# Graph kernel: first found tile chosen in its own step, and more tiles found by TensorE

## What was changed

The body of the loop grows from 8 to 12 steps, with one turn ahead of the loop (12 steps) where there were two (16). The lists `NP` give TensorE 354 tiles in layer 0 (346 before) and 316 in layer 1 (288 before); GpSimd gathers 1209 and 1247 tiles (1217 and 1275). In VectorE's step the first tile of a group is chosen in the group's own step, after `nodes` and ahead of `coefficients`; the third tile's block follows it. The choices of the group before stand ahead of `add`.

```diff
-EIGHT = 8
-LOOP = [2, FULL // EIGHT - 3]
-NP = [[2 if s < 8 or s >= FULL - 8 else [3, 3, 3, 2][s % 4] for s in range(FULL)], [3 if 8 <= s < FULL - 10 and s % 4 == 0 else 2 for s in range(FULL)]]
+TWELVE = 12
+LOOP = [1, FULL // TWELVE - 1]
+NP = [[2 if s < 8 or s >= FULL - 9 else [3, 3, 3, 3, 3, 2][s % 6] for s in range(FULL)], [3 - s % 2 if 8 <= s < FULL - 10 else 2 for s in range(FULL)]]
...
-                def found_rows(new, old, back):
-
-                    old_tiles = old.found_tiles(n)[-2:] if old else []
-                    new_tiles = new.found_tiles(n) if new else []
-                    for i in range(max(len(old_tiles), len(new_tiles), 1)):
-                        if i < len(new_tiles):
-                            block_rows(new, new_tiles[i])
-                        if i == 0 and back:
-                            add(back)
-                        if i < len(old_tiles):
-                            pick_rows(old, old_tiles[i])
-                        if 2 <= i < len(new_tiles):
-                            pick_rows(new, new_tiles[i - 2])
...
                 def step(gs):
-                    found_rows(gs[0], gs[1], gs[3])
-                    if n == 1 and gs[1]:
-                        scores(gs[1])
-                    if n == 1 and gs[0]:
-                        last_edges(gs[0])
-                    if gs[1]:
-                        nodes(gs[1])
-                    if n == 1 and gs[1]:
-                        coefficients(gs[1])
-                    if gs[1]:
-                        spread(gs[1])
+                    new, old, back = gs[0], gs[1], gs[3]
+                    tiles = new.found_tiles(n) if new else []
+                    left = old.found_tiles(n)[1:] if old else []
+                    for i in range(max(len(left), 2)):
+                        if i < min(len(tiles), 2):
+                            block_rows(new, tiles[i])
+                        if i < len(left):
+                            pick_rows(old, left[i])
+                        if i == 0 and back:
+                            add(back)
+                    if n == 1 and old:
+                        scores(old)
+                    if n == 1 and new:
+                        last_edges(new)
+                    if old:
+                        nodes(old)
+                    for tile in tiles[0:1]:
+                        pick_rows(new, tile)
+                    for tile in tiles[2:]:
+                        block_rows(new, tile)
+                    if n == 1 and old:
+                        coefficients(old)
+                    if old:
+                        spread(old)
```

More of the change, by code:

```diff
@@ L99, in in_loop @@
     if isinstance(i, int):
-        return count(i * EIGHT + r)
-    at = LOOP[0] * EIGHT + r
-    return count(at) + (i - LOOP[0]) * (count(at + EIGHT) - count(at))
+        return count(i * TWELVE + r)
+    at = LOOP[0] * TWELVE + r
+    return count(at) + (i - LOOP[0]) * (count(at + TWELVE) - count(at))
 class Group:
@@ L111, in __init__ @@
         self.q = r % 4
-        self.s = i * EIGHT + r
+        self.s = i * TWELVE + r
         self.tail = isinstance(self.s, int) and self.s == FULL
@@ L138, in of_loop @@
     def of_loop(self):
-        return self.s if isinstance(self.s, int) else LOOP[0] * EIGHT + self.r
+        return self.s if isinstance(self.s, int) else LOOP[0] * TWELVE + self.r
     def gathered_tiles(self, n):
@@ L173, in step @@
     def step(i, r):
-        body([Group(i, r - d, k) if not isinstance(i, int) or 0 <= i * EIGHT + r - d < NG else None for d in range(lag + 1)])
-    for t in range(LOOP[0] * EIGHT):
+        body([Group(i, r - d, k) if not isinstance(i, int) or 0 <= i * TWELVE + r - d < NG else None for d in range(lag + 1)])
+    for t in range(LOOP[0] * TWELVE):
         step(0, t)
@@ L179, in over_steps @@
     with eng.Fori(*LOOP) as i:
-        for u in range(EIGHT):
+        for u in range(TWELVE):
             step(i, u)
-    for t in range(LOOP[1] * EIGHT, NG + lag):
+    for t in range(LOOP[1] * TWELVE, NG + lag):
         step(0, t)
@@ L189, in all_steps @@
     for s in range(NG + lag):
-        if s == LOOP[0] * EIGHT:
+        if s == LOOP[0] * TWELVE:
             too_far = look(eng)
@@ L565, in one_pass @@
                     for s in range(NG):
-                        if s == LOOP[0] * EIGHT and isinstance(k, int):
+                        if s == LOOP[0] * TWELVE and isinstance(k, int):
                             too_far = look_beyond(pool)
```

## The program it belongs to

```python
h = jnp.maximum(_layernorm(x), 0.0)
x = x + _L0_gnn_ref(h, edge_index, edge_weight1, edge_attr_3, edge_attr_5, L0_gnn_W)   # src = h[edge_index[0]]; segment_sum
h = jnp.maximum(_layernorm(x), 0.0)
x = x + _L1_gnn_ref(h, ...)
# layer 1: x = h[src]; a = tanh(relu(x_hat . y_hat / sqrt(32))), msg = sum_b c_b (x @ W_b); segment_sum(a * msg); relu
```

## Baseline

| what | value |
|---|---|
| median of 3 runs (lowest to highest) | 3236.42 us (3236.01 to 3238.23) |
| the profiled execution: its time, its span | 3235.66 us, 3233.6 us |
| granted TensorE clock, mean | 0.986 |
| busy: TensorE, VectorE, ScalarE, GpSimd | 92%, 81%, 24%, 73% |
| gathers: L553, x2492 | mean 948 ns, idle before them 814.7 us |
| find: L625, x8876 matmuls | 1941.0 us busy, mean 372 ns |
| block: L946, x634 | mean 1079 ns |
| choice: L955 and L960, x634 each | mean 677 and 620 ns |
| spread: L1039, x522 | mean 1286 ns |

### One profiled run, no edit

How to read it: one execution, slowest core, us unless ns; L and a number is a source line. 1 busy time by engine, 2 the same in 40 slices (tenths; PEclk the granted TensorE clock), 3 DMA queues, 4 the chain that set the end, 5 groups by cost and what they waited for, 6 DMA issues and landing times.

```text
span 3233.6 us, 110560 instructions
## 1 busy us (share of the span) xinstructions
PE 2979.6 (92%) x44178; PEld 2643.7 (82%) x44178; DVE 2622.7 (81%) x4044; ACT 782.9 (24%) x1648; POOL 2372.2 (73%) x2497
## 2 busy tenths in 40 slices
PE   2999999999999999999799999999999999999997
PEld 2888888888888888888688888888888888888887
DVE  7777777777777777777678889898899899888886
ACT  1000000000000000000333343443443433434342
POOL 6777777777777777777477777777777777777773
PEclk9999999999999999999699999999999999999998
DMA  4111111111111111111232333333333333333331
GB/s 141 31 29 28 26 28 28 28 28 28 28 27 28 28 28 28 28 28 30 73 58 58 60 55 59 58 56 60 57 56 59 56 58 58 56 59 58 57 61 43
DMA packets 218759, 150.69 MB, mean 47 GB/s; under 512 B 122168, under 2 KB 199501, under 8 KB 218319
## 3 DMA queue, kind: packets, MB, share of 16 engines
q1 hardware_dynamic: 137999, 100.77, 12.4%
q0 software_dynamic: 79744, 40.99, 12.0%
q10 hardware_dynamic: 576, 2.40, 0.2%
HBM read 135.72 MB, written 8.22 MB: 45 GB/s over the span
## 4 chain that ended last, share of the span: by engine, by line
PE 29%; DVE 13%; issue 6%; DVEq 2%; ACT 2%; ACTq 0%
PE ps L625 18%; PE ps L651 7%; DVE room L1039 5%; DVE scratch L955 3%; DVEq L1052 2%; DVE blocks L946 2%; PE ps L682 1%; DVE coef L1020 1%; PE ps L638 1%; DVE squares L1047 1%; DVE aggT L1057 1%; PE ps L588 1%; ACT att L794 1%; ACT p_left L826 1%; PE ps L664 0%
## 5 line engine op out<-in xcount | busy, mean ns | idle before, releaser
L553 POOL DMA_INDIRECT xg<-h_table,idx x2492 | 2361.4, 948 | 814.7 <-issue 728.6
L625 PE MATMUL ps<-h,blocks 128*128 128x448 f32 x8876 | 1941.0, 372 | 175.7 <-DVE scratch L955 144.4
L625 PEld LDWEIGHTS ps<-h,blocks 128*128 128x128 f32 x8876 | 1630.1, 188 | 340.2 <-issue 200.5
L946 DVE TENSOR_TENSOR blocks<-scratch,ps 128x896 fp32r<-128x896 int16 x634 | 683.8, 1079 | 53.9 <-PE ps L625 53.9
L1039 DVE TENSOR_TENSOR room<-coef,ps 128x756 f32<-128x756 f32 (+1 forms) x522 | 649.5, 1286 | 17.0 <-issue 0.4
L819 ACT ACTIVATE p_left<-ps 32x168 f32<-32x168 f32 (+1 forms) x262 | 78.5, 300 | 1617.6 <-PE ps L682 1610.2
L682 PE MATMUL ps<-room,xg 128*32 128x56 f32 (+3 forms) x25008 | 428.0, 209 | 5.9 <-DVE room L1039 5.6
L955 DVE SCALAR_TENSOR_TENSOR scratch<-ramp_sb,scratch,ps 128x448 f32<-128x448 f32 x634 | 429.1, 677 | 5.3 <-issue 0.3
L682 PEld LDWEIGHTS ps<-room,xg 128*32 128x32 f32 x25008 | 368.0, 110 | 77.4 <-issue 66.9
L960 DVE TENSOR_REDUCE xg<-scratch 128x32 f32<-128x448 f32 x634 | 393.0, 620 | 23.8
L1057 DVE TENSOR_TENSOR aggT<-aggT,ps 64x128 f32 (+1 forms) x262 | 74.1, 283 | 346.4 <-PE ps L664 336.0
(11 more groups left out here) (102 smaller groups left out, 837.7 us busy)
## 6 DMA issues: line engine op xcount, KB each, us to landing
xg<-h_table,idx POOLq DMA_INDIRECT x2492
rows_b<-typ_short SPq DMA_DIRECT2D x130, 258.0 KB
scratch<-q_short SPq DMA_DIRECT2D x260, 96.0 KB, 3.3
rows_b<-dst_short SPq DMA_DIRECT2D x130, 126.0 KB
coef<-in_edge_dram SPq DMA_DIRECT2D x130, 54.0 KB
att_tab<-p_table SPq DMA_DIRECT2D x393, 8.1 KB
p_table<-room SPq DMA_DIRECT2D x8, 297.0 KB, 3.7
X<-in_x_dram SPq DMA_DIRECT2D x7, 224.0 KB, 4.1
```

The costliest lines, as they stand in the source:

```text
L553: pool.indirect_dma_start(xg[:, g.q, t - g.s * J, :], None, h_table[n], bass.IndirectOffsetOnAxis(ap=idx[:, t:t + 1], axis=0)).then_inc(L. ...
L625: last = pe.matmul(found_ps[b], blocks[:, b, c, :], h_2[:, a, c], start=(c == 0 and a == 0), stop=(c == NCH - 1 and a == 1))
L946: dve.tensor_tensor(blocks[:, b], q_b[:, g.b, i, :].unsqueeze(1).broadcast_to([P, NCH, P]), block_ps.unsqueeze(2).broadcast_to([P, NCH, P] ...
```

## Timing with the edit

Run time went down by 1.1%.

The changed kernel takes 3202.07 us (median of 4 runs, 3200.61 to 3204.17) against 3237.32 us (3236.01 to 3238.57) in the same comparison: 35.3 us less, ratio 0.9892 with a 95% interval of 0.9875 to 0.9909. That is faster by about twice what was forecast, and inside the range.

What follows compares the result with a forecast made beforehand. GpSimd's gathers were taken to pace layer 0, with TensorE and VectorE nearly full in layer 1. Gains of about 10 us in layer 0 and some 5 to 10 in layer 1 gave 3220 us, range 3194 to 3248.

Steps and rivals of the forecast that it cites:

- The ceiling of 45 us from 36 gathers fewer: Both layers: 8 gathers fewer in layer 0 and 28 in layer 1, at 1.25 us each, cap the gain at 45 us.
- Layer 0, "about 10 us gained": Layer 0: GpSimd keeps setting the pace and TensorE can pay for 8 more tiles; about 10 us gained.
- 40 us of idle TensorE: Layer 0 stretch: TensorE's idle time, said to cover the 23 us that the 8 added found tiles cost it.
- Layer 1's middle, 12.2 to 12.4 us a group: Layer 1's loop groups: about 12.2 to 12.4 us each after the change, where they took 12.26.
- The quarter tile more: Layer 1, per group: added found-tile work, making 12.17 us for TensorE (11.45 before) and 11.6 for VectorE (11.0 before).
- Layer 1's ends, "5 to 10 us": Layer 1's last groups: no longer short of gathers, they should end sooner; some 5 to 10 us gained.
- Two waits counted as two: Layer 1: new order removes TensorE's 82.8 us find wait for VectorE's choice and fills VectorE's 61.0 us wait for attention.
- The way to a slower end: Layer 1: third find and spread wait for each other, 0.4 us more on 112 groups, near 3270 us; slower 0.18.
- the 12.17 of work I had added up: Layer 1, per group: TensorE's work with a quarter tile more, 12.17 us where it was busy 11.45.

## Looking back

### Why the direction was right and the size was not

The main cause, with the number: VectorE's add of an old window stood ahead of the choice that frees TensorE's next find. With the add put behind that choice and nothing else changed, the kernel took 3211.68 us against 3235.08, 23.4 us of the 35.3; with the whole new order and the old lists it took 3213.81. Both then stand on the number of gathers, which GpSimd then issues almost without a pause at 1.25 us each. The rest, 12 to 14 us by these medians, came only with the added found tiles, and those could be afforded only with the rest of the new order: with the new lists and the add out of the way, but a group's last two tiles still chosen a step later, the kernel took 3232.75 us, and with the new lists and the old order 3349.54 us (some 21 us of that at the turns of the longer loop).

- **The ceiling of 45 us from 36 gathers fewer.** The price of 1.25 us a gather held, the attribution did not. The new order alone gained 21.4 us with no gather less, so this was no ceiling; that the total stayed under it is luck. In layer 0 the 8 gathers were worth what was said: with the new order the last add of that layer came at 1557.17 us with 1217 gathers and at 1547.43 us with 1209, 9.7 us for 8 x 1.25. In layer 1 the 28 gathers were worth 1.4 us (1634.6 us with the old list, 1633.2 with the new one, both in the new order), as the layer then stood on TensorE, busy for 98.8% of the stretch after.
- **Layer 0, "about 10 us gained" (measured 18.9): the step that failed.** I took GpSimd to issue gathers without a pause, and so to set the pace of the layer already before the change. For the 8 gathers the 10 us were right; the other 9 us or so are pauses that I had put at nothing. The groups went at the pace of the find and its choice, 12.4 to 12.5 and 9.6 us. GpSimd ran ahead of them, and from 1067 us on, its four buffers full, it stood for TensorE, as in the last of these rows of the timeline before:

```profile
1346.67 0.65 PE L664 MATMUL ps<-squares,p_left 84*64 84x128 f32 x4
...
1347.45 0.28 DVE L1057 TENSOR_TENSOR aggT<-aggT,ps 64x128 f32 x1 [2.40 <-PE ps L664]
1347.66 0.67 DVE L955 SCALAR_TENSOR_TENSOR scratch<-ramp_sb,scratch,ps 128x448 f32<-128x448 f32 x1
...
1348.47 3.07 PE L625 MATMUL ps<-h,blocks 128*128 128x448 f32 x14 [0.27 <-DVE scratch L955]
...
1349.02 0.95 POOL L553 DMA_INDIRECT xg<-h_table,idx  x1 [0.84 <-PE ps L682]
```

  The rows above it show why: VectorE's add waits 2.40 us for the window that TensorE places, the choice stands behind the add, and TensorE's next find behind the choice. Over the stretch from 200 to 1450 us these waits were (total us, times, longest):

```profile
DVE aggT L1057 <- PE ps L664: 250.7, 103, 2.5
...
PE ps L625 <- DVE scratch L955: 37.4, 100, 0.7
```

  The second is nearly all of the 40 us of idle TensorE that I meant to spend on the added tiles. With the add moved alone no find in that stretch waits for a choice, and layer 0 ended 8.7 us sooner. GpSimd's mean of 1.256 us a gather, beside 1.249 in layer 1, was the sign: 23 gathers came more than 1.3 us after the one before them and lost 11 us in all, 14 of them after 1020 us; after the change 7, all at the start, lost 3.
- **Layer 1's middle, 12.2 to 12.4 us a group.** Right: 12.247 us, where it took 12.205. The quarter tile more was paid by the waits that went away, and the added tiles brought the middle nothing.
- **Layer 1's ends, "5 to 10 us" (measured 17.6, and 15.7 over the whole layer): the term that was mis-sized.** I took the last groups as short of gathers. They were not: they ran at 11.58 us, the length of a ring of waits over three engines, through choice, find, projection, attention, coefficients and spread, and now run at 10.6 us, where TensorE is busy all the time. About 1 us on some 18 groups is the gain (16.5 us).
- **Two waits counted as two.** The find's 82.8 us and the coefficients' 61.0 us were read as separate losses of two engines. They lie beside one ring, which has to be shortened to gain from either. The run with the choice behind the coefficients shows it: it put 1.25 us of VectorE's work back into the ring (and 1.08 us more in groups of three found tiles), and layer 1 grew by 84.4 us.
- **The way to a slower end.** The third block behind scores and the first choice did not cost what was feared: TensorE's finds waited 12.9 us for blocks in the stretch, against 82.8 us for choices before.

The Trainium skill ("Perfetto Trace Analysis", "Optimization Strategy") says that a kernel can have several regimes with a different most-contended engine in each. The trace agrees in part: what limits a stretch changed, though the busiest engine did not (TensorE, 97% and 93% in the two layers before). In layer 0 before, GpSimd stood for TensorE only from 1067 us on, and the same change moved layer 1's middle by +4.0 us (96 periods of 0.042) and its ends by -17.6 us. The same page of the Trainium skill ("Identifying the Most-Contended Engine") names the engine by its occupancy, and for TensorE asks for its share of the peak matmul rate and the busy share of its weight loads instead; for layer 1 before, with weight loads at 85% and VectorE at 90%, that alone does not show that the ends hung on a ring over three engines.

What stays open: how layer 1's gain divides between the add, the choice in its own step and its place ahead of the coefficients when all 316 tiles are found, since these were undone one at a time only in part. That the middle of layer 1 takes 12.25 us a group rather than the 12.17 of work I had added up is, by its size, the turns of the loop (below); what makes those is not shown.

### What to carry to other kernels

Before waits on two engines are added up, follow one wait's releaser round: if the chain comes back to the same operation one period later, its length is the price of a group, and an operation that nobody in the chain needs (here an add of 0.28 us, which in layer 0 also waited over 2 us for another engine) should leave it first. Price a change by stretches with the same mix of work, with the periods of one operation as the clock, since the ends of a layer can gain what its middle does not. And a producer that runs ahead looks like the engine that sets the pace until its buffers are full: compare its mean interval with its steady one.

### Unexpected: waits at the turn of the loop

With twelve steps in the body of VectorE's loop, the first block of each turn waits for nothing that the profile shows, once in 147 us (twelve groups); these are two of them in the timeline after, layer 1:

```profile
2027.98 1.09 DVE L946 TENSOR_TENSOR blocks<-scratch,ps 128x896 fp32r<-128x896 int16 x1 [1.21 <-issue]
...
2175.31 1.09 DVE L946 TENSOR_TENSOR blocks<-scratch,ps 128x896 fp32r<-128x896 int16 x1 [0.98 <-issue]
```

Layer 1 after has seven such waits, 0.51 to 1.21 us and 6.0 us in all. The seven periods from add to add that hold them are together 7.7 us longer than the other periods of their kind (13.2 to 13.9 us against a mean of 12.4). Over the 96 periods of the middle that is 0.08 us each, the difference between 12.25 and 12.17 us. In the kernel before no block shows such a wait of over 0.3 us. With the new lists and the old order the waits in layer 1 were 1.02 to 1.98 us. The length of the body is not the whole of it: the new order with the old lists and eight steps shows four such waits in layer 1, 0.34 to 1.03 us. One of the instruction queues moved more; this is its line before, and then after:

```profile
q14 instruction: 83, 0.68, 0.1%
```

```profile
q14 instruction: 193, 1.58, 0.2%
```

The Trainium skill ("Runtime: NRT & Kernel Launch", "Instruction fetch mechanics") says that a taken branch to code outside the small fetched window has to load it first. That the waits come once a turn, and that the queue moved 1.58 MB where it was 0.68 (1.09 with the new order and eight steps), agrees with it; no run here changed the length of the body alone, so the cause is not shown.
